# Inverse transforms: waves made in pairs on alternating row groups, and half of VectorE's copies of x given to ScalarE

## The chip, the cores and the metric

The program runs on all 8 cores of one Trainium2 chip, two images of the batch of 16 on each core. The cores don't talk to each other. The metric is the device time in microseconds of the slowest core, and the tables of the profile are of that core. On a core TensorE multiplies matrices into PSUM, VectorE, ScalarE and GpSimd work element by element, and DMA queues move data to and from the memory outside.

## The reference

Four layers with a skip connection each, on x of shape (16, 256, 256, 32); `_gn` is a group norm over 16 groups of 2 channels. The change lies in the inverse transforms of layers 1 and 3.

```python
x = x + _L0_conv_ref(_gn(x), grid, W)      # spline, per channel
x = x + _L1_conv_ref(_gn(x), ...)          # spectral layer
x = x + _L2_conv_ref(_gn(x), w, b)         # scan over the rows
x = x + _L3_conv_ref(_gn(x), ...)          # spectral layer

# layer 1: DCT along y, FFT along x, 32 x 32 modes kept and mixed over channels
vt = jnp.einsum('ijab,ejab->eiab', R, vt[..., :KX, :KY])
u = jnp.fft.irfft(spec, n=nX, axis=-2, norm='ortho')
u = jnp.einsum('kn,bcxk->bcxn', D, u)
return jax.nn.relu(jnp.moveaxis(u, -3, -1) + x @ W.T + b)

# layer 3: 2-d FFT, 16 x 16 modes kept and mixed over channels
filt_low = jnp.einsum('bijc,coij->bijo', x_ft[:, :kmax, :kmax, :], kernel)
x_filt = jnp.fft.irfftn(x_filt_ft, axes=(1, 2))
return jax.nn.gelu(x_filt + jnp.einsum('bhwc,co->bhwo', x, conv_w) + conv_b)
```

## The kernel before

X (the tensor "images") holds both images of a core for the whole program; a row of the image is cut into 64 columns j of 4 points x 32 channels on the 128 partitions. Each layer is a few blocks in which the five engines run their own queues, written out by hand in program order and tied by semaphores. The block of the change is `inverse(layer)`, called for layers 1 and 3 after the mixed modes lie in the tensor "spectrum_stage".

The inverse works through 64 chunks: a chunk is two columns j of one image, all 256 rows of it. 16 chunks make a segment (half an image), so there are four segments. For a chunk TensorE makes four matmuls (L1112; eight records in the profile, since a float32 matmul is recorded as two): the stationary operand is MIXER, of which 64 partitions hold a wave (the inverse transform along one axis) and 64 the channel weights; the moving operand is MOVING, of which 64 partitions hold the basis of the other axis, set once, and 64 a copy of x. So the sum gives the spectral part and the 1 x 1 convolution at once. There are two halves k, 0 and 1, each with its own MIXER and MOVING, and four MOVING tiles in turn.

The work around a chunk n:

- `stage` (L1012) copies x into half k of the chunk's MOVING tile. GpSimd does k = 1 in both layers. ScalarE does k = 0 in layer 1, VectorE does it in layer 3. The copy waits for the sum of chunk n - 4.
- Layer 1: VectorE adds and clamps out of PSUM into X (L1164) and measures the result for the next norm (L1169). Six PSUM banks take the sums in turn.
- Layer 3: ScalarE makes the gelu out of PSUM (L1142), VectorE adds it to X three chunks later (L1161, `finish`), TensorE turns the finished columns four chunks later (L1072, `turn_out`), ScalarE copies them out of PSUM (`copy_out`, which calls the helper at L1123), and a DMA takes them to the output. Four PSUM banks take the sums, two the turned columns.

The wave of a segment is made in four parts, called waves here. `make_wave` (L1087) makes one: 8 channels x 2 halves = 16 matmuls of 32 rows x 64 columns (32 records). The 32 rows are one of the four row groups of the array, and wave b of a segment reads row group b; the 16 results fill one PSUM bank. `wave_out` (L998 on VectorE, the helper at L1123 on ScalarE) copies the two halves of a wave from PSUM into MIXER; in layer 1 ScalarE does both, in layer 3 ScalarE does k = 0 and VectorE k = 1. The first four waves are made ahead of the loop, the waves of the next segment ahead of every fourth chunk (0, 4, 8 and 12 of a segment), and they are taken out at chunk 3, 7, 11 and 15 (on ScalarE in layer 3 at 1, 5, 9 and 13). Two banks take them in turn. GpSimd also writes the channel weights of the next segment into MIXER (`spread_weights`, L1005), twice in a segment.

Of the kernel before, what the change touches and what calls it, by code (L numbers as in the profile page):

```python
# [16 lines left out]
def build_program(nc, x, grid, spline_w, r_pack, w1t, b1, w2, b2, k_pack, w3, b3,  # L17
# [7 lines left out]
    B, H, W, C = x.shape  # L25
    Q = P // C
# [14 lines left out]
    with ctx:  # L41
# [15 lines left out]
        dk = sb("w_inverse", W)  # L57
# [875 lines left out]
        def inverse(layer):  # L933
# [41 lines left out]

                return w if w < WAVES else NBANK + w % 2

            def next_wave(n, place):

                s, m = divmod(n, PER_SEGMENT)  # L980
                return (s + 1) * WAVES + m // EVERY if s + 1 < SEGMENTS and m % EVERY == place else None

            def mixer_free(eng, s):

# [15 lines left out]
            def spread_weights(eng, k, s):  # L1000
# [4 lines left out]
                return eng.tensor_copy(MIXER[k][OF_X[k], half_of(s)], src.unsqueeze(1).broadcast_to([HALF, JH, HALF]))\  # L1005
                          .then_inc(weights_spread, 1)

            def stage(eng, copy, k, n):

                if n >= len(MOVING):  # L1010
                    eng.wait_ge(summed, n - len(MOVING) + 1)
                copy(MOVING[n % len(MOVING)][k][OF_X[k]], columns(n)[OF_X[k]].rearrange("p h j -> p j h")).then_inc(staged[k], 1)  # L1012

            def unit(v):

# [3 lines left out]
            with nc.Block() as block:  # L1019
# [43 lines left out]
                @block.tensor  # L1063
                def _(eng):
                    def turn_out(v):
                        e, group, half = unit(v)
                        eng.wait_ge(added, (v // 2 + 1) * 2)
                        if v >= 2:
                            eng.wait_ge(out_copied, v - 1)
                        x = X[:, e * HW:(e + 1) * HW].rearrange("p (h j) -> p j h", j=J)  # L1070
                        for jj in range(4):
                            last = eng.transpose(PS[:, TURN_BANK + v % 2, jj * P:(jj + 1) * P],  # L1072
                                                 x[:, group * 4 + jj, half * P:(half + 1) * P], ident[:, :])
                        last.then_inc(out_turned, 1)

                    def make_wave(w):
                        s, b = divmod(w, WAVES)
                        e = s // 2
                        if w >= WAVES + 2:
                            for k in range(2):  # L1080
                                eng.wait_ge(waves_out[k], w - 1)
                        for ci in range(8):
                            g, i = divmod(b * 8 + ci, CG)
                            rows = slice(g * C, (g + 1) * C)
                            for k in range(2):
                                along = dk[rows, :].rearrange("p (j q) -> p j q", q=Q)[:, half_of(s), 2 * k:2 * k + 2]
                                last = eng.matmul(PS[OF_WAVE[k], wave_bank(w), ci * HALF:(ci + 1) * HALF],  # L1087
                                                  spectrum[rows, e * HALF:(e + 1) * HALF, i], along,
                                                  start=True, stop=True)
                        last.then_inc(wave, 1)  # L1090

                    eng.wait_ge(dealt, 4)
                    for w in range(WAVES):
                        make_wave(w)
                    for n in range(CHUNKS):
                        if n < len(MOVING):
                            eng.wait_ge(waves_set, (n + 1) * 2)
                        s = n // PER_SEGMENT
                        if n % PER_SEGMENT == 0:
                            eng.wait_ge(weights_spread, (s + 1) * 2)  # L1100
                            for k in range(2):
                                eng.wait_ge(waves_out[k], (s + 1) * WAVES)
                        w = next_wave(n, 0)
                        if w:
                            make_wave(w)
                        for k in range(2):
                            eng.wait_ge(staged[k], n + 1)
# [12 lines left out]
                @block.scalar  # L1120
                def _(eng):
                    def copy(dst, src):
                        return eng.activation(dst, src, ACT.Copy)  # L1123

                    def copy_out(v):
                        eng.wait_ge(out_turned, v + 1)
                        if v >= OUTS:
                            eng.wait_ge(sent[v % OUTS], v // OUTS * 16)
                        copy(OUT_T[v % OUTS], PS[:, TURN_BANK + v % 2, :]).then_inc(out_copied, 1)

                    for g in (0, 1):
                        deal(copy, g)
                    for w in range(WAVES):
                        wave_out(eng, copy, 0, w)
                    for n in range(CHUNKS):
                        if layer == 1:
                            stage(eng, copy, 0, n)
                        else:
                            eng.wait_ge(summed, n + 1)
                            if n >= 4:  # L1140
                                eng.wait_ge(added, n - 3)
                            eng.activation(ACTT[n % 4], PS[:, n % NBANK, :], ACT.Gelu_apprx_tanh,  # L1142
                                           bias=cbias[:, n // CPI:n // CPI + 1]).then_inc(gelu_done, 1)
                            if n >= UNIT_LAG:
                                copy_out(n - UNIT_LAG)
                        w = next_wave(n, 3 if layer == 1 else 1)
                        if w:
                            for k in range(2 if layer == 1 else 1):
                                wave_out(eng, copy, k, w)
                    for v in range(max(0, UNITS - UNIT_LAG), UNITS):  # L1150
                        copy_out(v)

                @block.vector
                def _(eng):
# [22 lines left out]
                    for n in range(CHUNKS + LAG if layer == 3 else CHUNKS):  # L1177
                        if layer == 1:
# [1 line left out]
                            if n:  # L1180
                                measure(n - 1)
                            continue
                        if n < CHUNKS:
                            stage(eng, eng.tensor_copy, 0, n)
                        if n >= LAG:
                            finish(n - LAG)
                        w = next_wave(n, 3)
                        if w:
                            wave_out(eng, eng.tensor_copy, 1, w)
                    if layer == 1:  # L1190
# [337 lines left out]
```

## Time and profile before

| | |
|---|---|
| median of three runs | 1229.97 us (1221.9 to 1230.96) |
| the profiled execution | 1225.76 us, span 1224.0 us on its slowest core |
| spans of the eight cores | 1205.6 to 1224.0 us |
| mean granted clock of TensorE on that core | 0.913 |
| inverse of layer 1 | about 565 to 673 us of the span |
| inverse of layer 3 | about 1051 to 1224 us of the span |
| busy over the whole span | PE 87%, DVE 71%, ACT 68%, POOL 29% |

PE is TensorE, PEld its weight loads, DVE is VectorE, ACT ScalarE, POOL GpSimd. A time in the profile is in microseconds from the start of the span. The two inverse blocks are some 280 us of the 1224; the rest is the same in both kernels.

### The profile page before, as it was taken

To read this page: it belongs to the slowest core of one execution; us is meant where nothing else is said; L and a number is where in the kernel's file an instruction comes from. 1 tells how busy PE (TensorE), PEld (TensorE's weight loads), DVE (VectorE), ACT (ScalarE), POOL (GpSimd) and SP (SyncE) were. 2 spreads that over 40 slices of the span, in tenths; PEclk is the share of its full clock that TensorE was granted. 3 is DMA by queue.
4 is the path that set the end of the run, shared out by engine and by line. 5 is a ranking of instruction groups with operands and counts; after the bars stand their busy time and mean duration, and the time that the engine had idled before them with its cause. 6 is when DMAs were issued, how large, how long until landed. Compare 5 with 4: busy or idle time off the path is not lost. (4 is left out here: it accounts for less than half of the span.)

```text
span 1224.0 us, 23562 instructions; the slowest of 8 cores (1205.6 to 1224.0 us)
## 1 busy us (share of the span) xinstructions
PE 1063.9 (87%) x9620; PEld 571.6 (47%) x9620; DVE 868.4 (71%) x1482; ACT 837.1 (68%) x974; POOL 356.0 (29%) x384
## 2 busy tenths in 40 slices
PE   5739999999999999736997589999999996699997
PEld 4512222222222237635764366666566664556664
DVE  5869989888989979735979434444444445898897
ACT  4649999999999985415997245555555553556565
POOL 4000000000000000004876134444444443668673
PEclk9869999999999999955989579999999999588889
DMA  8999999999998820350000000000000001022233
GB/s 244 275 275 237 232 236 232 229 230 229 240 234 198 191 48 2 104 175 7 3 2 1 16 1 1 1 1 1 1 1 1 1 1 70 3 87 104 104 119 140
DMA packets 66460, 130.78 MB, mean 107 GB/s; under 512 B 9984, under 2 KB 10624, under 8 KB 64048
## 3 DMA queue, kind: packets, MB, share of 16 engines
q1 hardware_dynamic: 65520, 128.67, 41.5%
q8 instruction: 77, 1.26, 0.5%
q0 software_dynamic: 832, 0.59, 0.2%
q14 instruction: 31, 0.25, 0.1%
HBM read 95.68 MB, written 33.55 MB: 106 GB/s over the span
## 5 line engine op out<-in xcount | busy, mean ns | idle before, releaser
L581 PE MATMUL ps<-arena,w_taps 128*32 128x512 f32 x3072 | 361.4, 601 | 17.2 <-ACT arena L567 13.5
L567 ACT ACTIVATE arena<-arena,spline_knots 128x2048 f32<-128x2048 f32 x192 | 363.7, 1987 | 12.4 <-DVE arena L533 12.4
L533 DVE TENSOR_SCALAR arena<-arena,spline_knots 128x2048 f32<-128x2048 f32 x192 | 255.6, 1339 | 41.1 <-DMA arena<-turned_x 27.5
L1306 DVE SCALAR_TENSOR_TENSOR arena<-ps,small,arena 128x128 f32<-128x128 f32 (+1 forms) x256 | 90.1, 352 | 197.8 <-PE ps L1440 197.1
L581 PEld LDWEIGHTS ps<-arena,w_taps 128*32 128x32 f32 x3072 | 85.7, 109 | 292.0 <-issue 159.4
L1440 PE MATMUL ps<-arena,w_taps 128*128 128x130 f32 (+1 forms) x1024 | 192.2, 313 | 28.4 <-DVE arena L1306 28.3
L1374 POOL TENSOR_TENSOR images<-images,arena 64x256 f32<-64x256 f32 (+1 forms) x192 | 133.4, 695 | 218.0 <-ACT arena L1335 208.0
L1440 PEld LDWEIGHTS ps<-arena,w_taps 128*128 128x128 f32 x1024 | 141.4, 200 | 95.0 <-DVE arena L1306 94.9
L1012 POOL COPY arena<-images 64x512 f32<-64x512 f32 x128 | 161.3, 1289 | 53.7 <-PE ps L1112 52.7
L664 POOL MEMSET arena<- 128x1024 f32 x2 | 1.9, 951 | 502.8 <-PE ps L752 502.8
L1112 PE MATMUL ps<-arena 128*64 128x256 f32 x1024 | 142.9, 420 | 4.9 <-DVE arena L1012 4.3
L1335 ACT ACTIVATE arena<-ps,small 128x520 f32<-128x520 f32 x64 | 44.5, 695 | 114.5 <-DVE arena L1306 112.1
L1321 ACT ACTIVATE arena<-images,row_shift,row_scale 128x256 f32<-128x256 f32 x189 | 108.8, 593 | 4.2 <-PEq L465 2.9
L1123 ACT ACTIVATE arena<-ps 128x512 f32<-128x512 f32 (+1 forms) x108 | 88.2, 817 | 17.6 <-PE ps L1087 8.3
L1112 PEld LDWEIGHTS ps<-arena 128*64 128x64 f32 x1024 | 71.0, 148 | 50.1 <-issue 11.9
L1142 ACT ACTIVATE arena<-ps,small 128x512 f32<-128x512 f32 x64 | 44.5, 696 | 54.8 <-PE ps L1112 54.1
L1087 PE MATMUL ps<-w_inverse,spectrum_stage 32*64 32x64 f32 x1024 | 65.8, 297 | 15.9 <-DVE spectrum_stage L972 6.5
L1409 PE MATMUL ps<-arena,w_forward 128*64 128x256 f32 x256 | 78.8, 403 | 0.1
L1161 DVE TENSOR_TENSOR images<-images,arena 128x512 f32<-128x512 f32 x64 | 68.8, 1076 | 13.2 <-ACT arena L1142 13.2
L1012 DVE COPY arena<-images 64x512 f32<-64x512 f32 x64 | 72.5, 1136 | 0.0
L1087 PEld LDWEIGHTS ps<-w_inverse,spectrum_stage 32*64 32x64 f32 x1024 | 62.0, 213 | 22.5 <-issue 9.4
L333 PE MATMUL ps<-ident,arena 128*128 128x128 f32 x256 | 46.5, 324 | 21.6 <-DMA arena<-in_x 21.1
(175 smaller groups left out, 1165.1 us busy)
## 6 DMA issues: line engine op xcount, KB each, us to landing
arena<-turned_x SPq DMA_DIRECT2D x256, 256.0 KB, 7.6
arena<-in_x SPq DMA_DIRECT2D x64, 256.0 KB, 6.2
turned_x<-images SPq DMA_DIRECT2D x16, 1024.0 KB, 11.7
out<-arena SPq DMA_DIRECT2D x64, 256.0 KB, 2.0
arena<-in_r_pack SPq DMA_DIRECT2D x8, 1024.0 KB, 7.4
arena<-in_k_pack SPq DMA_DIRECT2D x2, 1024.0 KB, 7.1
w_taps<-in_w SPq DMA_DIRECT2D x40, 4.0 KB, 1.7
w_forward<-in_c_dw POOLq DMA_DIRECT2D x1, 128.0 KB, 4.6
```

The source lines that it names most:

```text
L533: eng.tensor_scalar(SQ[n % 4], U4[i % 3], ktab[:, at + d:at + d + 1], ktab[:, at + 3 + d:at + 4 + d], ALU.max, ALU.min).then_inc(clamped, 1)
L567: eng.activation(SQ[n % 4], SQ[n % 4], ACT.Square, bias=ktab[:, at + 6 + d:at + 7 + d]).then_inc(squared, 1)
L581: last = eng.matmul(PS[q * C:(q + 1) * C, i % 4 * 2 + part, :], diag[:, at:at + C], SQ[n % 4][:, q * SC:(q + 1) * SC], start=(d == 0), sto ...
L1012: copy(MOVING[n % len(MOVING)][k][OF_X[k]], columns(n)[OF_X[k]].rearrange("p h j -> p j h")).then_inc(staged[k], 1)
L1087: last = eng.matmul(PS[OF_WAVE[k], wave_bank(w), ci * HALF:(ci + 1) * HALF], spectrum[rows, e * HALF:(e + 1) * HALF, i], along, start=True ...
L1112: last = eng.matmul(bank(n)[OF_X[k], :, jj], MIXER[k][:, n % CPI * 2 + jj, :], MOVING[n % len(MOVING)][k][:, jj, :], start=True, stop=True)
L1123: return eng.activation(dst, src, ACT.Copy)
L1306: eng.scalar_tensor_tensor(v, product((h - 1) % H), bias_neg2[:, :], z, ALU.max, ALU.add)\
L1321: ins = eng.activation(dst, src, ACT.Identity, bias=row_shift[half, e:e + 1], scale=row_scale[half, e:e + 1])
L1374: return eng.tensor_tensor(x, x, r[half, parity, :, :, shift:shift + J], ALU.add)
L1409: ins = eng.matmul(PS[e * 64:(e + 1) * 64, 6 + g // 2 % 2, g % 2 * 256:(g % 2 + 1) * 256], dw[:, q * 64:(q + 1) * 64], rhs[:, e, :, q * C: ...
L1440: last = eng.matmul(product(h), w, v, start=(shift == 1 and d == 0), stop=(d == 1))
```

## The change

Waves are made in pairs. `make_waves` takes several waves and goes through the eight channels, and for each channel through the waves, so that one matmul for half 0 and one for half 1 of the first wave are followed by those of the second, which stand on another row group and in another bank. The first four waves of an inverse are made in one such call. In the loop a pair is made ahead of chunk 0 and of chunk 8 of a segment. The two waves are taken out at chunks 3 and 6 behind the pair's own chunk (11 and 14 for the second pair), on ScalarE in layer 3 at 2 and 5 (10 and 13).

In layer 3 ScalarE copies x into half 0 of the odd chunks: that of chunk 1 ahead of the loop, that of chunk n + 2 ahead of the gelu of chunk n, for odd n. VectorE keeps the even ones. The matmuls for a chunk wait for the semaphore of the engine that made their copy.

```diff
+            def next_waves(n):
 
                 s, m = divmod(n, PER_SEGMENT)
-                return (s + 1) * WAVES + m // EVERY if s + 1 < SEGMENTS and m % EVERY == place else None
+                w = (s + 1) * WAVES + m // EVERY
+                return (w, w + 1) if s + 1 < SEGMENTS and m % (2 * EVERY) == 0 else ()
...
+            def halves(n):
+
+                return S("staged_by_scalar") if n % 2 else S("staged_by_vector"), n // 2 + 1
+
+            def staged_at(k, n):
+
+                return halves(n) if layer == 3 and k == 0 else (staged[k], n + 1)
...
-                    def make_wave(w):
...
-                        if w >= WAVES + 2:
+                    def make_waves(ws):
+
+                        if ws[0] >= WAVES + 2:
                             for k in range(2):
-                                eng.wait_ge(waves_out[k], w - 1)
-                        for ci in range(8):
-                            g, i = divmod(b * 8 + ci, CG)
-                            rows = slice(g * C, (g + 1) * C)
...
+                                eng.wait_ge(waves_out[k], ws[0])
+                        for i in range(CG):
+                            for w in ws:
+                                s, g = divmod(w, WAVES)
+                                e, rows = s // 2, slice(g * C, (g + 1) * C)
+                                for k in range(2):
+                                    along = dk[rows, :].rearrange("p (j q) -> p j q", q=Q)[:, half_of(s), 2 * k:2 * k + 2]
+                                    last = eng.matmul(PS[OF_WAVE[k], wave_bank(w), i * HALF:(i + 1) * HALF],
+                                                      spectrum[rows, e * HALF:(e + 1) * HALF, i], along,
+                                                      start=True, stop=True)
+                                if i == CG - 1:
+                                    last.then_inc(wave, 1)
...
-                    for w in range(WAVES):
-                        make_wave(w)
+                    make_waves(range(WAVES))
...
+                    if layer == 3:
+                        stage(eng, copy, 0, 1)
                     for n in range(CHUNKS):
...
+                            if n % 2 and n + 2 < CHUNKS:
+                                stage(eng, copy, 0, n + 2)
                             eng.wait_ge(summed, n + 1)
...
-                        w = next_wave(n, 3 if layer == 1 else 1)
+                        w = next_wave_out(n, (3, 6) if layer == 1 else (2, 5))
...
-                        if n < CHUNKS:
+                        if n < CHUNKS and n % 2 == 0:
                             stage(eng, eng.tensor_copy, 0, n)
...
-                        w = next_wave(n, 3)
+                        w = next_wave_out(n, (3, 6))
```

TensorE's queue at the start of layer 3's inverse, before. L1087 are the waves, L1112 the sums of chunks, L1072 the transposes on the way out; the count is that of matmuls in the program:

```order
L1087 MATMUL ps<-w_inverse,spectrum_stage 64x64 x80
L1112 MATMUL ps<-arena 64x256 x16
L1087 MATMUL ps<-w_inverse,spectrum_stage 64x64 x16
L1112 MATMUL ps<-arena 64x256 x4
L1072 MATMUL ps<-ident,images 128x128 x4
```

The same place in the changed kernel, where these lines are L1104, L1128 and L1089:

```order
L1104 MATMUL ps<-w_inverse,spectrum_stage 64x64 x96
L1128 MATMUL ps<-arena 64x256 x20
L1089 MATMUL ps<-ident,images 128x128 x4
L1128 MATMUL ps<-arena 64x256 x4
L1089 MATMUL ps<-ident,images 128x128 x4
```

Six waves stand ahead of the first chunk where there were five, and the next group of waves comes ahead of chunk 8 and has 32 matmuls, where 16 came ahead of chunk 4.

ScalarE's queue in the loop of layer 3, before; L1142 is the gelu, L1123 on 128 partitions the copy of turned columns, on 64 the copy out of a wave:

```order
444 L1142 ACTIVATE arena<-ps,small 128x512
445 L1123 ACTIVATE arena<-ps 128x512
446 L1123 ACTIVATE arena<-ps 64x8x64
447 L1142 ACTIVATE arena<-ps,small 128x512
448 L1123 ACTIVATE arena<-ps 128x512
449 L1142 ACTIVATE arena<-ps,small 128x512
```

And in the changed kernel (the gelu is L1162, the copies L1139):

```order
448 L1162 ACTIVATE arena<-ps,small 128x512
449 L1139 ACTIVATE arena<-ps 128x512
450 L1139 ACTIVATE arena<-ps 64x8x64
451 L1139 ACTIVATE arena<-images 64x512
452 L1162 ACTIVATE arena<-ps,small 128x512
453 L1139 ACTIVATE arena<-ps 128x512
454 L1162 ACTIVATE arena<-ps,small 128x512
455 L1139 ACTIVATE arena<-ps 128x512
456 L1139 ACTIVATE arena<-images 64x512
```

A copy from "images" now stands ahead of every other gelu.

## Rows read from the trace of the kernel before

**Rows 1.** Chain that ended last, from 1050 us on: shares by line.

```profile
by line: PE ps L1112 30.0%; PE ps L1072 20.2%; PE ps L1087 17.3%; DVE arena L1012 12.5%; DVE images L1161 11.5%; ACT arena L1123 1.3%; DVE spectrum_stage L972 1.2%; ACT arena L1142 1.2%; DVE arena L998 1.1%; issue 1.0%
```

**Rows 2.** Same chain in order of time: start us, us, what.

```profile
1101.42 2.10 PE ps L1087 x31
1103.52 1.52 PE ps L1112 x8
1105.04 1.09 PE ps L1072 x4
1106.13 1.60 PE ps L1112 x8
...
1124.88 1.01 PE ps L1112 x8
1125.89 0.79 PE ps L1072 x4
```

**Rows 3.** Windows of layer 3: length; busy PE, PEld, DVE, ACT, POOL; PEclk, DMA, GB/s.

```profile
1061.13:1081.43 20.30, 17.23 (x145) 11.61 (x145) 18.52 (x15) 10.59 (x14) 19.19 (x12) 0.84 0.11 40
1081.43:1184.03 102.60, 102.60 (x802) 69.43 (x801) 92.64 (x95) 61.06 (x90) 71.53 (x45) 0.87 0.27 101
1184.03:1215.30 31.27, 28.33 (x189) 17.71 (x188) 30.69 (x31) 20.08 (x32) 17.22 (x13) 1.00 0.36 135
...
1104.00:1107.00 3.00, 3.00 (x16) 1.54 (x14) 1.56 (x3) 1.30 (x2) 1.05 (x1) 0.50 0.00 0
```

**Rows 4.** Groups of instructions in 1081.43 to 1184.03: busy us, mean ns, idle before.

```profile
L1012 DVE COPY arena<-images 64x512 f32<-64x512 f32 x42 | 47.0, 1120 | 0.0
...
L1142 ACT ACTIVATE arena<-ps,small 128x512 f32<-128x512 f32 x40 | 27.9, 698 | 37.4 <-PE ps L1112 37.1
```

**Rows 5.** Timeline of layer 3, VectorE and GpSimd: start us, us, what.

```profile
1190.59 1.20 POOL L1012 COPY arena<-images 64x512 f32<-64x512 f32 x1 [0.31 <-PE ps L1112]
1190.75 1.61 DVE L1161 TENSOR_TENSOR images<-images,arena 128x512 f32<-128x512 f32 x1
1192.28 0.73 DVE L1012 COPY arena<-images 64x512 f32<-64x512 f32 x1
...
1192.38 1.59 POOL L1012 COPY arena<-images 64x512 f32<-64x512 f32 x1 [0.60 <-PE ps L1112]
...
1210.06 0.71 DVE L1161 TENSOR_TENSOR images<-images,arena 128x512 f32<-128x512 f32 x1
1210.69 0.73 DVE L1012 COPY arena<-images 64x512 f32<-64x512 f32 x1
```

**Rows 6.** First four waves, layer 1: windows of L1087 alone, then the timeline.

```profile
566.90:568.40 1.50, 1.49 (x24) 1.50 (x26) 0.50 0.07 8
568.40:568.90 0.50, 0.50 (x20) 0.50 (x18) 0.50 0.06 8
...
569.90:570.40 0.50, 0.50 (x22) 0.50 (x18) 0.50 0.09 9
...
566.91 6.83 PE L1087 MATMUL ps<-w_inverse,spectrum_stage 32*64 32x64 f32 x128 [5.00 <-ACT spectrum_stage L1123]
...
573.79 1.03 ACT L1123 ACTIVATE arena<-ps 64x512 f32<-64x512 f32 x1 [0.43 <-PE ps L1087]
```

**Rows 7.** Timeline of layer 1's loop: start us, us, what.

```profile
582.10 1.89 POOL L1005 COPY arena<-wc_scaled 64x2048 f32<-64x2048 f32 x1
...
587.39 3.94 ACT L1123 ACTIVATE arena<-images 64x512 f32<-64x512 f32 x4
...
588.69 2.17 PE L1087 MATMUL ps<-w_inverse,spectrum_stage 32*64 32x64 f32 x32
...
590.78 3.67 PE L1112 MATMUL ps<-arena 128*64 128x256 f32 x32
...
591.35 2.19 ACT L1123 ACTIVATE arena<-ps 64x512 f32<-64x512 f32 x2
...
648.31 16.49 POOL L1012 COPY arena<-images 64x512 f32<-64x512 f32 x16 [1.31 <-PE ps L1112]
```

More of the change, by code:

```diff
@@ L976, in wave_bank, with next_wave_out @@
                 return w if w < WAVES else NBANK + w % 2
-            def next_wave(n, place):
+            def next_waves(n):
                 s, m = divmod(n, PER_SEGMENT)
-                return (s + 1) * WAVES + m // EVERY if s + 1 < SEGMENTS and m % EVERY == place else None
+                w = (s + 1) * WAVES + m // EVERY
+                return (w, w + 1) if s + 1 < SEGMENTS and m % (2 * EVERY) == 0 else ()
+            def next_wave_out(n, places):
+                s, m = divmod(n, PER_SEGMENT)
+                pair, at = divmod(m, 2 * EVERY)
+                if s + 1 < SEGMENTS and at in places:
+                    return (s + 1) * WAVES + pair * 2 + places.index(at)
+                return None
             def mixer_free(eng, s):
@@ L1011, in stage @@
                     eng.wait_ge(summed, n - len(MOVING) + 1)
-                copy(MOVING[n % len(MOVING)][k][OF_X[k]], columns(n)[OF_X[k]].rearrange("p h j -> p j h")).then_inc(staged[k], 1)
+                copy(MOVING[n % len(MOVING)][k][OF_X[k]], columns(n)[OF_X[k]].rearrange("p h j -> p j h")).then_inc(staged_at(k, n)[0], 1)
             def unit(v):
@@ L1074, in turn_out @@
                         last.then_inc(out_turned, 1)
-                    def make_wave(w):
-                        s, b = divmod(w, WAVES)
-                        e = s // 2
-                        if w >= WAVES + 2:
+                    def make_waves(ws):
+                        if ws[0] >= WAVES + 2:
                             for k in range(2):
-                                eng.wait_ge(waves_out[k], w - 1)
-                        for ci in range(8):
-                            g, i = divmod(b * 8 + ci, CG)
-                            rows = slice(g * C, (g + 1) * C)
[L1085 to L1090, printed above, removed]
+                                eng.wait_ge(waves_out[k], ws[0])
[10 more added lines that the diff above has]
+                                    last.then_inc(wave, 1)
                     eng.wait_ge(dealt, 4)
-                    for w in range(WAVES):
-                        make_wave(w)
+                    make_waves(range(WAVES))
                     for n in range(CHUNKS):
@@ L1102, in _ @@
                                 eng.wait_ge(waves_out[k], (s + 1) * WAVES)
-                        w = next_wave(n, 0)
-                        if w:
-                            make_wave(w)
+                        if next_waves(n):
+                            make_waves(next_waves(n))
                         for k in range(2):
-                            eng.wait_ge(staged[k], n + 1)
+                            eng.wait_ge(*staged_at(k, n))
                         if n >= NBANK:
```

## The prediction

> **What bounds the kernel now.** I read the chain that ended last first. From the start of layer 3's inverse to the end [rows 1] puts TensorE at its head three times (the sums over a chunk, L1112; the transposes on the way out, L1072; the waves, L1087) and VectorE behind it. In order of time [rows 2] a chunk takes 1.01 + 0.79 = 1.80 us of TensorE and a wave 2.10 us, and the chunks behind some waves are slower (1.52 + 1.09, then 1.60). So I cut the loop of layer 3 into three stretches [rows 3]: 20.3 us up to chunk 8, 102.6 us for chunks 8 to 47 with ten waves, 31.3 us for the last 16 chunks, which have no wave. In the middle one TensorE is busy from end to end: 40 x 1.80 = 72.0, ten waves 21.0, and 9.6 left, which are the slow chunks: seven of the ten waves have them, at about 1.4 us each. The granted clock there is 0.50, the lower of its two levels (1.2 of 2.4 GHz), right behind a wave; the mean of the stretch is 0.87, that of the last stretch 1.00 [rows 3].
>
> Next I asked what would be late if TensorE were faster. VectorE is busy for 92.6 of the 102.6 us [rows 3], but its instructions are stretched: a copy of x takes 1120 ns in the mean [rows 4], while with GpSimd idle a copy takes 0.73 us, an addition 0.71, and they start 0.63 us apart [rows 5]. The long ones lie on a copy of GpSimd: the addition that starts 0.16 us after GpSimd's copy takes 1.61 us; the copy that starts 0.10 us ahead of one takes 0.73 us, and GpSimd's grows to 1.59 [rows 5]. One waits for the other. If the two never overlap, the middle stretch holds 80 VectorE instructions x 0.63 + 40 GpSimd copies x 1.03 + 5 spreads x 1.89 (both as they stand in layer 1, [rows 7]) = 50.4 + 41.2 + 9.5 = 101.1 us, against 102.6 measured. So two resources are full, not one: TensorE, and whatever VectorE and GpSimd share. The Trainium skill (SBUF — State Buffer, "Who interferes with whom") calls that an exclusive lock on a pair of ports, held for a whole instruction by a VectorE copy in its fast mode or by one with two inputs from SBUF. The rows agree.
>
> Layer 1's inverse is another matter. There ScalarE makes the first half's copy of every chunk and takes both halves of each wave out: 3.94 + 2.19 = 6.1 us for four chunks and a wave, where TensorE needs 2.17 + 3.67 = 5.8 [rows 7]. ScalarE has no slack there.
>
> **The change part by part.** *Waves in pairs.* Each wave keeps its 16 matmuls, but those of two waves alternate, and the two read different row groups. Now 16 matmuls (32 records) on one row group take 2.17 us [rows 7]. What alternation gives can be seen at one place: at the start of the inverse four waves run back to back, each on its own row group. They take 6.83 us, not 4 x 2.17 = 8.68, and [rows 6] show where it went: 24 records in the first 1.5 us (16 per us), 20 in the 0.5 us around the first change of row group (40 per us), 22 in 0.5 us around a later one. Where two row groups meet, both run. A pair of 64 records costs 64 / 40 = 1.6 us at that rate, 2.2 us if it just takes one wave's length, 6.83 / 2 = 3.4 us if only its borders overlap, 4.3 us if nothing does. I take 2.2 us, the row of the one wave, since each of the two streams still has its own 16 matmuls to go through.
>
> The Trainium skill (TensorE: Matmul & The Clock Gate, "Part 3: Packing small matmuls — row/col tiling") says that a weight load overlaps matmuls in flight only when the row group differs. By that rule the pair takes one wave's length too; [rows 6] agree.
>
> In the middle stretch five pairs make 11.0 us in place of 21.0. The slow chunks follow a wave, in which TensorE has little in flight; with five pairs instead of ten waves I take three times 1.4 us (0 and 7 us are the bounds). TensorE's need: 72.0 + 11.0 + 4.2 = 87.2 us.
>
> *Every other copy moved to ScalarE.* VectorE loses 20 of its 80 instructions there: 60 x 0.63 + 41.2 + 9.5 = 88.5 us for the shared resource. ScalarE gains 20 copies of 3.94 / 4 = 0.985 us [rows 7]: its 61.1 us [rows 3] become 80.8, under the 87.2 and 88.5 of the other two, so the copies are covered. In its queue the copy for chunk n + 2 stands ahead of the gelu of chunk n, so this gelu, VectorE's addition behind it and the transposes behind that can come 1 us later; by the banks of PSUM TensorE may be three chunks further by then, 5.4 us. The wait that the copy carries, on the sum of chunk n - 2, is over, since the gelu ahead of it waited for that of n - 1. GpSimd's queue and the output DMAs are not touched. The larger need holds: **middle stretch 102.6 to 88.5, -14.1 us**. Bounds: 83.0 (no slow chunk, the shared resource never last) gives -19.6; 97.5, where ScalarE's in-order waits cost 2 us more than 17.5 in each 8 chunks, gives -5.1.
>
> *Last stretch.* TensorE needs 16 x 1.80 = 28.8 us; the shared resource, which now holds 31 VectorE instructions and 13 of GpSimd [rows 3], keeps 24 and 13: 24 x 0.63 + 13 x 1.03 = 28.5. I take 28.9: **-2.4 us** (bounds 0 and -2.5).
>
> *First stretch.* GpSimd is busy for 19.2 and VectorE for 18.5 of 20.3 us [rows 3]. Two copies leave VectorE, about 1 us each: **-2.0 us**. TensorE alone would need 2.2 + 8 x 1.80 = 16.6, so -3.7 is one bound, 0 the other.
>
> *The four waves at the start, in both layers.* All four now end together. At 40 to 44 records per us they take some 3.0 us and not 6.83, but ScalarE's four copies out (about 1.05 us each) begin only then: 3.0 + 4.2 = 7.2 us from the start of the first wave, where the last now ends after 7.9 [rows 6]. **-0.6 us in each layer, -1.2**; bounds -1.6 and +0.2 each (2.1 and 3.9 us for the four).
>
> *The loop of layer 1.* Bound by ScalarE, whose work stays the same: **0**. What is moved could hurt here: the first wave of a pair is taken out behind four copies, 3.94 us, of which ScalarE has done one (0.9 us of TensorE's time for a chunk) when TensorE turns to the pair. A pair of 2.2 us is done within the remaining 3.0, a longer one makes ScalarE wait. Bounds -2 and +2.
>
> Sum: -14.1 - 2.4 - 2.0 - 1.2 = -19.7 us. The profiled execution took 1225.76 us (span 1224.0), which gives 1206.1; the median of the three runs is 4.2 us higher, which gives 1210.3. I say **1208 us**.
>
> **Rivals.** *1. The pair does not overlap* (4.3 us). This one ends on the other side. For it: most of the start burst runs at the single rate; the overlap is seen for short moments only. Against it: the rate in those moments [rows 6]. It decides from a pair of 3.0 us on, in ScalarE's queue in layer 1: six pairs x (4.3 - 3.0) = +7.8 us. In layer 3 the middle stretch becomes 72.0 + 21.5 + five pairs with two slow spells each (14.0) = 107.5, +4.9; with -2.4 and about -1 elsewhere the sum is +9.3: some 1237 us.
>
> *2. ScalarE's order becomes the bound in layer 3.* For it: it is the one engine that gets work, and each of its kinds of instruction waits for another engine. Against it: 37.4 us of idle time ahead of its gelus in the middle stretch [rows 4], of which it spends 20. With the 97.5 us of above: -5.1 - 2.4 - 1.2 = -8.7, some 1219 us.
>
> *3. TensorE is the only bound.* VectorE and GpSimd find ways to overlap, as they did in the last stretch (31 x 0.63 + 13 x 1.03 = 32.9 us by the count, in 31.3). No slow chunk, and all lower bounds: -19.6 - 2.5 - 3.7 - 3.2 - 2 = -31.0, some 1197 us.
>
> By the lock of the Trainium skill's page on SBUF, rival 3 cannot be reached: the 88.5 would hold as it stands. The overlap of the last stretch speaks against reading it that strictly.
>
> **How the numbers follow.** Forecast 0.66, rival 1 0.08, rival 2 0.16, rival 3 0.10. The range of 1195 to 1224 us reaches from rival 3 over rival 2 and leaves out rival 1 and some of the tails. A measurement of this kernel tells about 1% from no change, and faster by over 1% is below 1217.7 us. The forecast and rival 3 lie there, less a tenth of the forecast that loses half its gain, with a small part of rival 2: 0.75. Within 1%: the rest of these and half of rival 1: 0.20. Slower by over 1%, above 1242 us: the far half of rival 1, 0.05.
>
> **What would show it.** In the profile of the changed kernel a pair (64 records) should take 2.0 to 2.4 us and the four first waves 2 to 4 us; chunks 8 to 47 of layer 3 some 88 us, with VectorE's copies still over 0.9 us in the mean; the last 16 chunks 1.80 us apart; fewer spells of the lower clock; the loop of layer 1 as long as now, with no new wait of ScalarE for the waves. I am wrong if a pair takes over 3 us, if TensorE waits for ScalarE's copies or for the additions ahead of its transposes, or if the clock falls after every pair.

## The result, and the profile after

| kernel | median us (runs) | ratio to before, 95% interval |
|---|---|---|
| before | 1223.86 (6) | |
| changed | 1197.53 (6) | 0.9770 [0.9744, 0.9797] |
| changed, run again beside other kernels | 1197.58 (4) | 0.9796 [0.9778, 0.9814] |

In some executions the cores of one die run longer at a lower clock: the medians are over all timed runs, the ratios leave such runs out, and each ratio is to the kernel before as timed beside it.

The changed kernel is 26.3 us faster, inside the range of 1195 to 1224 and 10.5 us below the 1208 forecast. Its profiled execution took 1197.59 us (span 1195.8), 28.2 less than that of before. In the new line numbers L1104 is the waves, L1128 the sums over a chunk, L1089 the transposes out, L1029 the copies of x on VectorE and GpSimd, L1139 ScalarE's copies, L1162 the gelu, L1181 VectorE's addition in layer 3.

The first view is the timeline of TensorE at the waves (start us, us, what): the four waves at the start of layer 1, then a pair of layer 1 and one of layer 3.

```profile
564.96 2.42 PE L1104 MATMUL ps<-w_inverse,spectrum_stage 32*64 32x64 f32 x128 [5.01 <-ACT spectrum_stage L1139]
...
584.55 2.18 PE L1104 MATMUL ps<-w_inverse,spectrum_stage 32*64 32x64 f32 x64
...
1140.37 2.18 PE L1104 MATMUL ps<-w_inverse,spectrum_stage 32*64 32x64 f32 x64
```

A pair of 64 records takes what one wave of 32 took (2.17, [rows 7]), and the four first waves 2.42 us for their 128, where they took 6.83 [rows 6]. Next the three stretches of layer 3, cut at the same instructions as in [rows 3] (length; busy PE, PEld, DVE, ACT, POOL; granted clock, DMA share, GB/s):

```profile
1056.14:1072.20 16.06, 15.21 (x144) 9.96 (x144) 14.02 (x13) 12.50 (x17) 14.88 (x10) 0.78 0.09 34
1072.20:1156.85 84.65, 82.87 (x801) 56.19 (x800) 82.62 (x71) 77.67 (x110) 77.34 (x47) 1.00 0.34 126
1156.85:1186.70 29.85, 28.42 (x190) 17.76 (x189) 28.25 (x25) 27.55 (x42) 21.10 (x14) 1.00 0.38 142
```

Against [rows 3] the first stretch loses 4.2 us, the middle one 18.0 and the last 1.4. From the first wave to the first sum over a chunk 1.4 us go in layer 1 (10.3 to 8.9) and 1.3 in layer 3; the loop of layer 1 loses 0.3. That is 26.6 of the 28.2 us. The rest lies ahead of the inverse of layer 1, which begins between 554 and 569 us on the eight cores of before and so differs more from core to core than this. The middle stretch takes 83.7 to 84.7 us on all eight cores (96.9 to 102.6 before), at a granted clock of 1.00 (0.87 to 0.95): the lower level of [rows 3] does not occur in it at all in this execution.

Who holds the middle now? The chain from 1040 us on, by line, and then the waits of the middle stretch (engine, line, waited for: us, times, longest):

```profile
by line: DVE images L1181 33.5%; DVE arena L1029 14.6%; PE ps L1128 11.0%; PE ps L1089 9.2%; DVE arena L1007 7.3%; issue 5.3%; PE ps L1104 4.1%; ACT arena L1139 2.2%; ACT arena L1162 2.1%; DVE arena L1014 1.9%; DVE spectrum_stage L972 1.4%;
```

```profile
PEld ps L1089 <- DVE images L1181: 7.2, 15, 0.9
...
DVE images L1181 <- ACT arena L1162: 1.9, 3, 0.9
PE ps L1089 <- DVE images L1181: 1.1, 3, 0.5
```

The chain has turned from TensorE [rows 1] to VectorE's additions, and the two agree on who comes last: the transposes wait for the additions. But a share of the chain is not what the engine can give back. TensorE is busy for 82.87 of 84.65 us; its own work is 72.0 + 5 x 2.11 = 82.6 (2.11 us from the start of a pair to the next sum). If VectorE cost nothing, 2.1 us would be gained here. In the middle stretch (busy us, mean ns, idle before) both kinds of VectorE's instructions are stretched beside GpSimd's copies, against the 0.71 and 0.73 us of [rows 5]:

```profile
L1029 POOL COPY arena<-images 64x512 f32<-64x512 f32 x42 | 65.7, 1603 | 7.2 <-PE ps L1128 7.1
L1181 DVE TENSOR_TENSOR images<-images,arena 128x512 f32<-128x512 f32 x41 | 53.0, 1315 | 2.0 <-ACT arena L1162 1.9
...
L1029 DVE COPY arena<-images 64x512 f32<-64x512 f32 x20 | 25.4, 1271 | 0.0
```

### The profile page after: what moved, and what is told of

Read it like the earlier page. It is cut to its first block and busy times, and to the rows that moved or that the text cites. A ratio compares the mean times of both kernels' runs of the same rounds, so it can differ in the third digit from the quotient of the medians.

```text
span 1195.8 us, 23552 instructions; the slowest of 8 cores (1190.6 to 1195.8 us)
## 1 busy us (share of the span) xinstructions
PE 1024.6 (86%) x9620; PEld 537.9 (45%) x9620; DVE 852.0 (71%) x1450; ACT 863.6 (72%) x1006; POOL 360.5 (30%) x384
## 5 line engine op out<-in xcount | busy, mean ns | idle before, releaser
L581 PEld LDWEIGHTS ps<-arena,w_taps 128*32 128x32 f32 x3072 | 85.3, 109 | 291.4 <-issue 170.5
L1029 POOL COPY arena<-images 64x512 f32<-64x512 f32 x128 | 165.6, 1339 | 23.3 <-PE ps L1128 22.7
L1128 PE MATMUL ps<-arena 128*64 128x256 f32 x1024 | 138.2, 407 | 13.0 <-ACT arena L1139 10.8
L1139 ACT ACTIVATE arena<-images 64x512 f32<-64x512 f32 x96 | 101.7, 1122 | 0.8 <-PE ps L1128 0.6
L1128 PEld LDWEIGHTS ps<-arena 128*64 128x64 f32 x1024 | 69.1, 143 | 59.5 <-ACT arena L1139 22.6
L1139 ACT ACTIVATE arena<-ps 128x512 f32<-128x512 f32 (+1 forms) x108 | 86.0, 807 | 8.9 <-PE ps L1104 4.7
L1181 DVE TENSOR_TENSOR images<-images,arena 128x512 f32<-128x512 f32 x64 | 79.4, 1264 | 6.5 <-ACT arena L1162 6.2
L1363 ACT ACTIVATE arena<-ps 128x512 f32<-128x512 f32 x64 | 37.9, 592 | 36.5 <-PE ps L1414 36.5
L1184 DVE SCALAR_TENSOR_TENSOR images<-ps,small,images 128x512 f32<-128x512 f32 x64 | 50.4, 787 | 15.5 <-PE ps L1128 15.5
L341 ACT ACTIVATE images<-ps 128x512 f32<-128x512 f32 x64 | 37.9, 598 | 30.9 <-PE ps L333 29.7
```

Of the source, the lines that this page charges most:

```text
L581: last = eng.matmul(PS[q * C:(q + 1) * C, i % 4 * 2 + part, :], diag[:, at:at + C], SQ[n % 4][:, q * SC:(q + 1) * SC], start=(d == 0), sto ...
L1181: eng.tensor_tensor(xe, xe, act, ALU.add).then_inc(added, 1)
```

## The experiments

Twelve runs. The table puts layer 3 of the kernels side by side: the middle stretch and its mean granted clock over the eight cores, how many falls to the lower level begin in it, and the last part from chunk 48 to the last transposes. With GpSimd's copies cut the output is not the reference's.

| kernel | middle us | clock | falls | last us | whole us | ratio to before |
|---|---|---|---|---|---|---|
| before: single waves, VectorE all copies | 96.9 to 102.6 | 0.87 to 0.95 | 3 to 6 | 34.7 to 36.1 | 1223.86 | 1 |
| pairs only | 93.5 to 95.4 | 0.91 to 0.95 | 1 to 2 | 35.8 to 36.1 | 1214.45 | 0.9912 [0.9879, 0.9944] |
| copies moved only | 95.7 to 102.6 | 0.88 to 0.96 | 2 to 7 | 31.7 to 31.8 | 1216.43 | 0.9935 [0.9906, 0.9965] |
| changed: both | 83.7 to 84.7 | 1.00 | 0 | 33.6 to 34.0 | 1197.53 | 0.9770 [0.9744, 0.9797] |
| pairs not alternating | 92.9 to 101.1 | 0.85 to 0.96 | 2 to 5 | 31.9 to 32.7 | 1224.43 | 1.0010 [0.9969, 1.0051] |
| every pair made twice | 96.1 to 96.4 | 0.95 | 3 | 31.9 to 32.7 | 1218.51 | 0.9953 [0.9930, 0.9976] |
| halves in the outer loop | 82.4 to 84.7 | 1.00 | 0 | 33.5 to 33.9 | 1197.83 | 0.9786 [0.9762, 0.9810] |
| pairs only, GpSimd's copies cut | 82.4 to 83.9 | 0.98 to 1.00 | 0 to 1 | 31.7 to 31.8 | 1194.16 | 0.9756 [0.9730, 0.9782] |
| changed, gelu in PSUM | 82.5 to 83.9 | 0.98 to 1.00 | 0 to 1 | 31.7 to 31.8 | 1193.47 | 0.9771 [0.9751, 0.9792] |
| pairs only, gelu in PSUM | 82.4 to 83.8 | 0.98 to 1.00 | 0 to 1 | 31.7 to 31.8 | 1193.48 | 0.9774 [0.9758, 0.9790] |
| before, gelu in PSUM | 99.8 to 102.7 | 0.88 to 0.91 | 5 to 7 | 31.7 to 31.8 | 1214.70 | 0.9938 [0.9921, 0.9954] |
| changed, less on ScalarE in layer 1 | 84.6 to 85.3 | 0.96 to 1.00 | 0 to 2 | 33.6 to 33.9 | 1194.95 | 0.9765 [0.9750, 0.9779] |

**Each half of the change alone.** Pairs with all copies on VectorE, as an edit of the changed kernel:

```diff
-                return halves(n) if layer == 3 and k == 0 else (staged[k], n + 1)
+                return staged[k], n + 1
...
-                            if n % 2 and n + 2 < CHUNKS:
-                                stage(eng, copy, 0, n + 2)
...
-                        if n < CHUNKS and n % 2 == 0:
+                        if n < CHUNKS:
```

> The changed kernel with VectorE making every copy of x for half 0 in layer 3 again; waves stay in alternating pairs. Chunks 8 to 47 of layer 3 took 84.6 us in the changed kernel with all of TensorE's granted clock at 1.00, and 102.6 before. Theory A (TensorE alone sets that stretch, and what was gained is the waves and the lower clock behind them): 84 to 88 us there, the whole within 5 us of the changed kernel. Theory B (VectorE and GpSimd share one resource, and it is just as full): the 40 copies bring 20 x 0.63 = 12.6 us back to it, 96 to 99 us there, the whole some 12 to 16 us over the changed kernel.

The other half puts `make_wave(w)`, one wave every fourth chunk, back in place of `make_waves(ws)` and leaves ScalarE's copies:

> The kernel before with only the copies of x for odd chunks moved to ScalarE in layer 3; waves one by one as before. Theory A: TensorE still needs 72.0 + 21.0 us for chunks 8 to 47, and the lower clock still comes behind the waves (5 to 10 us): 98 to 103 us there, the whole 2 to 8 us under the kernel before, mostly from the first and the last stretch. Rival (the lower clock came from TensorE's waits for VectorE, which the copies cause): clock 1.00 and 93 us there, the whole some 14 us under before.

Pairs alone bring 0.9%, moved copies alone 0.65%, both 2.0 to 2.3%: more than the sum. The table tells why. With single waves the moved copies leave the middle where it was and shorten only what lies around it: the last part by some 3.3 us and, from the first sum to the wave ahead of chunk 8, 16.4 to 19.7 us become 14.4 to 15.6. With pairs TensorE is fast enough for VectorE to matter: the middle is at 93.5 to 95.4, between what the two theories on pairs alone expected, and the moved copies bring it to 84.

**What makes a pair short.** Two waves back to back, not alternating:

```diff
-                        for i in range(CG):
-                            for w in ws:
+                        for w in ws:
+                            for i in range(CG):
```

> The changed kernel with the waves of a pair made one after the other (all eight channels of one, then of the next), pairs at the same places. A pair then takes 3.8 to 4.3 us and the four first waves 6.8. Theory (the clock falls behind a long spell in which only one row group works): it falls behind every pair of layer 3, chunks 8 to 47 take 72.0 + 20 + 5 x 1.4 to 2.8 = 99 to 106 us, the loop of layer 1 grows by about 1 us a pair through ScalarE's wait for the wave; the whole 15 to 28 us over the changed kernel. Rival (the clock falls by the number of bursts, and six of them are too few): 92 to 95 us for the stretch, clock near 1.00, the whole 10 to 14 us over the changed kernel.

Every pair but the first four waves made twice over, so that the array is kept as densely busy for twice as long:

```diff
-                        for i in range(CG):
+                        for i in list(range(CG)) * (2 if ws[0] else 1):
```

> The changed kernel with each pair in the loops made twice over, alternating, into the same banks (64 matmuls, 128 records; the second time writes the same values): a burst as long as the pair of the kernel without alternation, but with two row groups at work. It takes some 4.2 us. Theory (one row group alone is what lets the clock fall): clock 1.00, chunks 8 to 47 take 84.6 + 5 x 2.1 = 95 us, the loop of layer 1 grows by some 1.2 us a pair. Rival (the length of the burst lets it fall, however many row groups work): 102 us or more there, with spells at 0.50 behind each pair. In both the price of 2 us more for a pair in layer 1 is seen, about 7 us; the whole 17 to 27 us over the changed kernel.

And the same alternation with the two halves (k) in the outer loop:

```diff
-                            for w in ws:
+                            for k, w in [(k, w) for k in range(2) for w in ws]:
```

> The changed kernel with the order of a pair turned: for each channel first half 0 of both waves, then half 1 of both, so that the row group changes with every matmul and not with every second. Theory (each row group has its own chain of 16 matmuls, about 0.12 us each, and two chains run side by side): a pair still takes 2.1 to 2.2 us, and the whole is within 1% of the changed kernel. Rival (the chain is shorter when the next matmul of the same row group is three and not one away): 1.6 to 1.9 us a pair.

Pairs that do not alternate, in layer 3 (start us, us, what), and the window behind the second of them:

```profile
1084.66 3.69 PE L1104 MATMUL ps<-w_inverse,spectrum_stage 32*64 32x64 f32 x64
...
1103.97 3.75 PE L1104 MATMUL ps<-w_inverse,spectrum_stage 32*64 32x64 f32 x64
```

```profile
1107.70:1113.50 5.80, 5.80 (x26) 3.01 (x24) 2.61 (x4) 3.02 (x4) 1.85 (x2) 0.50 0.20 76
```

A pair made twice, and the windows behind it and over it:

```profile
1102.66 4.13 PE L1106 MATMUL ps<-w_inverse,spectrum_stage 32*64 32x64 f32 x128
```

```profile
1106.90:1110.30 3.40, 3.40 (x16) 1.76 (x16) 0.91 (x2) 1.29 (x3) 1.06 (x1) 0.51 0.03 8
1102.70:1106.80 4.10, 4.10 (x131) 4.03 (x132) 2.54 (x3) 2.68 (x5) 0.62 (x1) 1.00 0.33 121
```

The order of the matmuls alone is worth 1.5 us a pair (3.7 against 2.2). It is worth far more in the end, since the clock goes with it: at the end of pairs that do not alternate, or within 1.3 us behind it, it falls five times of five on six cores (middle 100.8 to 101.1 us) and twice on the other two (92.9). The doubled pair lasts even longer, 4.13 us, and falls behind three of five on every core. Both theories on the doubled pair missed, then, and neither the length of the burst nor its density alone decides. The order of halves and waves within an alternating pair does not matter (2.19 to 2.22 us). In layer 1 the loop takes 93.4 to 96.5 us with pairs of 4.13 us, where it takes 87.6 to 89.6 with 2.2. That is the price that rival 1 named, and by its way: ScalarE waits 6.9 to 8.0 us there for waves. With pairs of 3.7 us the loop takes 92.7 to 97.2, but at most 0.4 us of it is such a wait; ScalarE waits 5 to 8 us for the sums over a chunk, so there it is TensorE that is late.

**What VectorE and GpSimd share.** First, with pairs and all 64 copies on VectorE, GpSimd's copies in layer 3 are cut to one column:

```diff
-                            stage(eng, eng.tensor_copy, 1, n)
+                        if layer == 3 and n >= len(MOVING):
...
+                            eng.tensor_copy(MOVING[n % len(MOVING)][1][OF_X[1]][:, 0:1, 0:1],
```

> The kernel with pairs only (VectorE makes all copies of half 0 in layer 3), where GpSimd in layer 3 copies only one column of x for each chunk from the fifth on, so half 1 of the moving tile holds old values there and the output of layer 3 is not the reference's. Theory (VectorE is slow in layer 3 because GpSimd's copies shut it out): VectorE's copy and addition take 0.70 to 0.75 us nearly always, chunks 8 to 47 fall from 94 to 82.6 to 85 us and the last 16 chunks from 36 to 29. Rival (VectorE's instructions are slow for another reason, such as the reads of the other engines): 1.0 us and 94 us stay.

Then the other side: in the changed kernel the gelu is written back into its bank of PSUM, and the addition has one operand there instead of two in SBUF. The bank is then held until the addition, and the gelu no longer waits for an earlier addition to free its buffer (both left out here).

```diff
-                            eng.activation(ACTT[n % 4], PS[:, n % NBANK, :], ACT.Gelu_apprx_tanh,
+                            eng.activation(PS[:, n % NBANK, :], PS[:, n % NBANK, :], ACT.Gelu_apprx_tanh,
...
-                            eng.tensor_tensor(xe, xe, act, ALU.add).then_inc(added, 1)
+                            eng.tensor_tensor(xe, bank(n), xe, ALU.add).then_inc(added, 1)
```

> The changed kernel where ScalarE writes the gelu of layer 3 back into its PSUM bank and VectorE adds it from there, so the addition has one input in SBUF and not two. Layer 1's addition out of PSUM takes about 0.8 us beside GpSimd's copies. Theory (what VectorE and GpSimd exclude each other from is SBUF reads of VectorE's additions and copies): the additions take 0.75 to 0.85 us in place of 1.26, the last 16 chunks fall from 33.6 to 34.0 us to 29 to 31, chunks 8 to 47 from 84.6 to 82.6 to 83.5 (TensorE's own 72.0 + 10.6), the whole 5 to 8 us under the changed kernel. Rival (the sum's bank is now held until the addition, and TensorE waits for banks): no gain, or up to 10 us over it.

The first five times of this kernel leave two to go by (1194.92 and 1195.12 us). Once more:

> The changed kernel with layer 3's gelu written back into PSUM and read there by VectorE's addition, run again because most of the earlier timed runs of this kernel were disturbed. Its earlier trace had the addition at 0.73 us instead of 1.26, the middle stretch of layer 3 at 82.4 to 83.9 us on the eight cores and the last stretch at 31.7. Theory A (VectorE's additions with two SBUF operands were the last thing that still held TensorE up in the changed kernel, 2.1 us in the middle and 2 us in the last stretch): the time falls by about 4 us to 1192 to 1195, ratio to before 0.973 to 0.976. Rival (it only moves the end of layer 3's work, and what lies behind it takes the gain back): 1196 to 1199, ratio 0.977 to 0.980.

The same edit on pairs with all copies on VectorE, and on the kernel before:

> Pairs of waves, VectorE makes all 64 copies of x in layer 3, and the gelu is written back into PSUM, so that VectorE's addition reads one operand from PSUM. Theory A (the addition with two SBUF operands is what the lock between VectorE and GpSimd costs; with one operand in PSUM it takes 0.73 us whatever GpSimd does, and VectorE's copy about 0.95 to 1.15): VectorE needs 40 x (0.73 + 0.95 to 1.15) + 9.5 = 76.7 to 84.7 us in the middle stretch, TensorE 82.6, so the middle takes 82.5 to 85 and the whole 1193 to 1200, and the copies need not have gone to ScalarE. Theory B (VectorE's and GpSimd's copies hold each other up just as much): with a copy at 1.5 us VectorE needs 40 x (0.73 + 1.5) + 9.5 = 98.7, the middle takes 92 to 99 as it did with pairs and all copies on VectorE (93.5 to 95.4), and the whole 1208 to 1218.

> The kernel before with one thing changed: layer 3's gelu is written back into PSUM and VectorE's addition reads it there; single waves, VectorE makes all 64 copies. Theory A (the pairs are needed whatever VectorE does: each single wave costs TensorE about 2.1 us and leaves it at the lower clock behind it): the middle stretch stays where it was with single waves and half the copies moved, 95 to 102 us at a clock of 0.88 to 0.96, the last stretch falls to about 31.7, and the whole to 1210 to 1218. Rival (TensorE fell to the lower clock because it waited for VectorE; where nothing waits for VectorE it does not fall, and the middle is TensorE's work alone, 72.0 + 10 x 2.1 = 93): a middle of 92 to 94 us at a clock over 0.97, the whole 1203 to 1208.

Here are VectorE's copy and addition from 1056 us on (busy us, mean ns, idle before; and GpSimd's copies, where they stand in the group list) with pairs and all copies on VectorE; then with GpSimd's copies cut; then with the gelu in PSUM:

```profile
L1029 POOL COPY arena<-images 64x512 f32<-64x512 f32 x61 | 88.0, 1452 | 37.8 <-PE ps L1128 37.7
...
L1029 DVE COPY arena<-images 64x512 f32<-64x512 f32 x60 | 69.0, 1152 | 0.0
L1177 DVE TENSOR_TENSOR images<-images,arena 128x512 f32<-128x512 f32 x57 | 66.8, 1173 | 3.1 <-ACT arena L1158 3.1
```

```profile
L1029 DVE COPY arena<-images 64x512 f32<-64x512 f32 x64 | 56.2, 882 | 0.0
L1183 DVE TENSOR_TENSOR images<-images,arena 128x512 f32<-128x512 f32 x64 | 46.4, 726 | 22.7 <-ACT arena L1164 22.4
```

```profile
L1029 POOL COPY arena<-images 64x512 f32<-64x512 f32 x63 | 76.0, 1219 | 34.5 <-PE ps L1128 34.2
L1029 DVE COPY arena<-images 64x512 f32<-64x512 f32 x64 | 74.1, 1161 | 0.0
...
L1174 DVE TENSOR_TENSOR images<-ps,images 128x512 f32<-128x512 f32 x64 | 45.3, 708 | 9.5 <-ACT ps L1156 9.5
```

And their middle stretches on the slowest core of each, in the columns of the windows above, in the same order:

```profile
1077.43:1171.05 93.62, 86.83 (x802) 57.33 (x801) 90.50 (x89) 61.49 (x91) 68.35 (x45) 0.93 0.30 111
```

```profile
1071.30:1153.75 82.45, 82.45 (x801) 56.10 (x800) 68.30 (x94) 60.76 (x91) 25.24 (x44) 1.00 0.35 129
```

```profile
1073.05:1156.89 83.84, 83.84 (x802) 56.58 (x801) 77.13 (x94) 59.85 (x90) 58.81 (x46) 0.98 0.34 125
```

Without GpSimd's copies the addition takes 726 ns, with them 1173; with its second operand in PSUM it takes 708 beside GpSimd's copies as they are. So it is these that stretch it, and only when both operands are in SBUF. VectorE's copy, which reads and writes SBUF, stays at 1161 with the gelu in PSUM and falls to 882 only when GpSimd's is cut; why a copy with its one SBUF input is stretched too stays open. The Trainium skill (SBUF — State Buffer, "Who interferes with whom") has it that a VectorE instruction with two SBUF inputs contends with a GpSimd instruction that reads SBUF, and one with at most one SBUF input, outside the two-port modes, does not. The 1173, 726 and 708 ns agree.

Both bring the middle to 82.4 or 82.5 us on the cores where the clock stays up, which is TensorE's 82.6, with VectorE still making all 64 copies. Of the 93.62 us of pairs alone, 6.8 are idle time of TensorE and 4.4 are busy time above these 82.45, at a mean clock of 0.93. So with pairs the copies need not go to ScalarE at all, if the addition finds one operand in PSUM. The two kernels with the gelu in PSUM take 82.5 + 31.7 us for middle and last part where the changed one takes 84.6 + 33.8. Their medians are 4.1 us below its own (1193.5 against 1197.5). That is the time that was expected, but the ratio lies just above its range, and the intervals of the ratios overlap, so by these the three are not told apart. The traces show it on every core: from the first wave to the last transposes layer 3 takes 141 to 142 us in the changed kernel, 136 to 138 with the gelu in PSUM and 139 to 140 with that and all copies on VectorE, whose first stretch is some 1.5 us longer.

With single waves the same relief of VectorE does nothing for the middle:

```profile
1074.58:1177.20 102.62, 102.62 (x802) 69.47 (x801) 78.45 (x94) 59.75 (x91) 57.46 (x47) 0.88 0.28 104
```

TensorE is busy from end to end there, VectorE for 78 of 102.6 us. Theory A held (99.8 to 102.7, 1214.7 us) and the rival of 92 to 94 us fell: with single waves the clock does not fall because TensorE waits for VectorE. TensorE's work is 72.0 + 10 x 2.1 = 93, and the 5 to 7 falls bring the rest, (99.8 - 93) / 5 to (102.7 - 93) / 7 = 1.4 us each.

With pairs alone the falls are of another kind. Here TensorE is shown ahead of one of them on the slowest core, with the pair that follows; then the window ahead of the fall and the one from it on:

```profile
1112.16 0.85 PE L1089 MATMUL ps<-ident,images 128*128 128x128 f32 x4 [1.25 <-DVE images L1177]
1113.67 1.75 PE L1128 MATMUL ps<-arena 128*64 128x256 f32 x8 [0.66 <-DVE arena L1029]
1115.35 1.15 PE L1089 MATMUL ps<-ident,images 128*128 128x128 f32 x4
1116.43 1.81 PE L1104 MATMUL ps<-w_inverse,spectrum_stage 32*64 32x64 f32 x52
```

```profile
1107.00:1113.90 6.90, 3.88 (x26) 2.33 (x26) 6.90 (x6) 3.93 (x6) 6.90 (x5) 1.00 0.29 110
1113.90:1117.40 3.50, 3.50 (x44) 2.20 (x43) 3.50 (x4) 1.30 (x2) 1.86 (x2) 0.51 0.20 75
```

TensorE is busy for 3.88 of the 6.90 us, waiting for VectorE's copies and additions, and the clock falls ahead of the next pair. On all eight cores the falls in this kernel's middle stretch come 14.8 to 16.4 us behind the last pair, and TensorE stood idle for 2.2 to 3.2 of the 7 us ahead of them; in the kernels of single waves it stood idle for none of the 7 us ahead of any fall there. So relieving VectorE also gave back clock, once the waves were pairs.

**Layer 1.** GpSimd takes every eighth of ScalarE's copies:

```diff
-                            stage(eng, copy, 0, n)
+                            if n % 8 != 7:
+                                stage(eng, copy, 0, n)
...
+                        if layer == 1 and n % 8 == 7:
+                            stage(eng, eng.tensor_copy, 0, n)
```

> The changed kernel where GpSimd makes both copies of every eighth chunk in layer 1, one copy of ScalarE's less in eight. Theory (the loop of layer 1 is bound by ScalarE up to chunk 48, by VectorE after it): ScalarE's eight chunks take 11.3 us in place of 12.3, chunk 48 starts some 5 us earlier, the whole falls by 4 to 6 us. Rival (TensorE's matmuls or VectorE set the loop): under 1 us.

What TensorE waits for in layer 1 between 571 and 670 us, in the changed kernel and in this one:

```profile
PEld ps L1128 <- ACT arena L1139: 22.6, 29, 2.9
...
PE ps L1128 <- ACT arena L1139: 10.8, 9, 2.5
```

```profile
PEld ps L1133 <- POOL arena L1032: 11.3, 8, 1.6
PE ps L1133 <- POOL arena L1032: 7.6, 8, 1.2
```

The wait for ScalarE turned into one for GpSimd, and the loop stayed at 87.6 to 89.3 us (87.6 to 89.6). Some 2 us went behind it, from the last sum of layer 1 to layer 3's first wave (384.3 against 386.3 in the median of the cores), and the median is 2.6 us lower, where 4 to 6 had been expected; the ratio of 0.9765 lies within the changed kernel's interval. That ScalarE's copies alone set the loop is not borne out. Together with the gelu in PSUM it was not tried.

**The changed kernel once more**, on the chip of the single waves with the gelu in PSUM:

> The changed kernel as it is, beside the kernel of single waves with the gelu in PSUM on the same chip. Both theories expect 1194 to 1199 us again, a middle stretch of layer 3 of 84 to 85 us and a last one of 33.6 to 34.

1197.58 us; middle 83.6 to 85.1 with one fall on one core, last part 33.6 to 33.9.

## Why the prediction came out as it did

The sign, which term would be the largest and the price of a pair were right; the size was not: -19.7 us against -28.2 between the profiled executions. The time is that of rival 3 (TensorE the only bound, 1197), which had a chance of 0.10, and so is nearly the mechanism. That the time lies in the range is owed to the range, which reaches down to rival 3. One of the prediction's own signs of being wrong came, too: TensorE waits for the additions ahead of its transposes (7.2 and 1.1 us in the middle stretch).

- **The pair, 2.2 us:** right, 2.18 to 2.22. The reading of [rows 6], that both streams run where two row groups meet, held; pairs in the other order (3.7 us) show it from the other side.
- **The middle stretch, -14.1 us; -18.0 measured.** This is the step that failed: "The larger need holds", 88.5 us of a resource shared by VectorE and GpSimd. The lock is real, but the count of it is no lower bound. By the same count pairs with all copies on VectorE would need 101.1 us, and they took 93.5 to 95.4; the changed kernel's 84.65 is below its 88.5. The strict reading of the lock, by which rival 3 could not be reached, fell with it. That the count had met the 102.6 of before was a coincidence: there TensorE was last all the time, as single waves with the gelu in PSUM show. So "two resources are full, not one" was wrong for the kernel before. TensorE's 87.2 was too long as well: it held three slow places at 1.4 us, and none came here. What held is 72.0 + five pairs = 82.6, with 2.1 us of waiting for the additions.
- **ScalarE's order (rival 2):** did not bind. It is busy for 77.67 of 84.65 us (80.8 had been worked out), and VectorE waits 1.9 us for the gelu. With the gelu in PSUM the middle reaches 82.5 us with these copies still on ScalarE.
- **The last stretch, -2.4 us; -1.4 measured.** 29.85 us was reached, not 28.9, and the floor is lower than the 28.8 taken, since the stretch holds the transposes of 15 chunks and not 16: with the gelu in PSUM the same cut takes 28.05 us. With the additions out of GpSimd's way the last part, which runs on to the last transposes, takes 31.7 us instead of 33.6 to 34.0. But single waves with moved copies reach 31.7 as well, and both kinds of longer pairs 31.9 to 32.7, with both operands in SBUF. So the contention alone does not explain the missing time; what else it takes is open.
- **The first stretch, -2.0 us; -4.2 measured.** Mis-sized: two copies of 1 us each were taken off VectorE. It does have two instructions fewer there (15 to 13: three copies less, one addition more), but its busy time fell by 4.5 us (18.52 to 14.02): 3.4 by the copies, and 1.1 by the additions, which took 1322 ns each in place of 1801. From the first sum to the next waves it took 16.4 to 19.7 us before, 19.2 to 21.1 with pairs alone, and 13.9 to 14.9 with both. The bound of -3.7 was wrong too: it counted the transposes of eight chunks, where those of four lie in the stretch (16 of its 144 records; 64 are of the waves and 64 of the sums).
- **The start, -0.6 us in each layer; -1.4 and -1.3 measured.** Mis-sized: four waves at 40 to 44 records per us were costed at 3.0 us. With all four row groups alternating they take 2.42, which is 53 per us.
- **The loop of layer 1, 0:** -0.3. The kernels with longer pairs show what a pair of 3.7 us or more would have cost there.

## What to carry to other kernels

Before counting what an engine is worth, ask in which stretch it comes last: VectorE was busy for 90% of the middle stretch and relieving it there gained nothing until the waves were cheaper, and then some 10 us at once. Two changes that each look small can be worth more together than their sum, so time them in all four combinations. And where VectorE and GpSimd work side by side, look first at VectorE's instructions with two SBUF operands; leaving one operand in PSUM freed at least as much as handing half of VectorE's copies to another engine.

## What the chip showed that was not expected

Four waves on four row groups, alternating, take 2.42 us for 128 records; two take 2.18 for 64 and one 2.17 for 32. The cost is that of one stream. The clock fell to its lower level behind single waves (2.17 us, 2 to 7 of ten) and at the end of pairs that do not alternate (3.7 us, 2 or 5 of five), but hardly ever behind alternating pairs of 2.18 us (none of five on most cores, at most two). With pairs alone it fell elsewhere, behind waits of TensorE for VectorE. What in the burst decides is left open: doubled pairs, just as dense, fell behind three of five.
